# Two graph layers on one core: in blocks 1 to 7 TensorE's two sums are taken a step apart

## The edit

TensorE's `step` is split in two. Block 0 keeps the order A of k, E of k. In blocks 1 to 7 A of steps 0 and 1 come first, then E of step k is preceded by A of step k + 1; the last A of a block is followed by two E. ScalarE and VectorE copy A's sums ahead of their step 2 and E's ahead of their step 3 (before: both ahead of step 3). No computation and no buffer is added or taken away.

```diff
--- before.py
+++ after.py
@@ -29,6 +29,7 @@
 LOGITS, GATES, GATED, TANH, RESIDUAL, NORMED = 5, 6, 7, 8, 9, 11
 OWN = 7
 AHEAD = 4
+AHEAD_A = 2
 ONES = P
 SHIFT = 1.0 / 15.0
 FOLD = -1.0 / 240.0
@@ -773,7 +774,7 @@
             for whole, hi in ((Wsa_sb, Wsa_hi), (Wg_sb, Wg_hi)):
                 act.copy(hi[:, :, :], whole[:, :, :]).then_inc(s_oh, 1)
 
-            def high_parts(count):
+            def high_A(count):
 
                 after(act, s_q, count * TPB)
                 for c in range(KC):
@@ -782,6 +783,8 @@
                     else:
                         act.wait_ge(s_afu, (count + 1) * NT)
                     act.copy(otA_hi[:, c, :], accA[c][:, :]).then_inc(s_oh, 1)
+
+            def high_E(count):
                 for c in range(KC):
                     if c == 0:
                         act.wait_ge(s_sum, 2 * count + 2)
@@ -800,8 +803,10 @@
             def block_steps(p, slot):
                 n0 = p * NT + NT
                 for k in range(NT):
+                    if k == AHEAD_A:
+                        high_A(p)
                     if k == AHEAD - 1:
-                        high_parts(p)
+                        high_E(p)
                     step(n0 + k, flat(slB[:, bass.ds(p, 1), :]), slot, k)
                     for t in range(TPB):
                         if k == EPI[t] + GATES:
@@ -816,7 +821,8 @@
             with act.Fori(SLOTS - 1, NB - 1) as p:
                 block_steps(p, p - (SLOTS - 1))
             high(NB * NT, 0)
-            high_parts(NB - 1)
+            high_A(NB - 1)
+            high_E(NB - 1)
 
             def gates4(t):
                 act.wait_ge(s_lg4, t + 1)
@@ -1012,14 +1018,18 @@
                                          scalar=qsr[:, col:col + 1], in1=af[:, k % AF_SLOTS, :].bitcast(F32),
                                          op0=ALU.min, op1=ALU.mult).then_inc(s_em, 1)
 
-            def low_parts(count):
-
-                banks = [*zip(accA, (otA_hi, ) * KC, (otA_lo, ) * KC), *zip(accE, (otE_hi, ) * KC, (otE_lo, ) * KC)]
-                for k, (acc_ps, hi, lo) in enumerate(banks):
-                    c = k % KC
-                    dve.wait_ge(s_oh, 2 * KC * count + 3 + k)
-                    dve.tensor_tensor(lo[:, c, :], acc_ps[:, :], hi[:, c, :].bitcast(F32), ALU.subtract)\
+            def low_parts(count, first, acc_ps, hi, lo):
+
+                for c in range(KC):
+                    dve.wait_ge(s_oh, 2 * KC * count + 3 + first + c)
+                    dve.tensor_tensor(lo[:, c, :], acc_ps[c][:, :], hi[:, c, :].bitcast(F32), ALU.subtract)\
                         .then_inc(s_ol, 1)
+
+            def low_A(count):
+                low_parts(count, 0, accA, otA_hi, otA_lo)
+
+            def low_E(count):
+                low_parts(count, KC, accE, otE_hi, otE_lo)
 
             def logits(nt, t, qE=qE, qA=qA):
                 i = t % 2
@@ -1158,8 +1168,10 @@
             def block_steps(p):
                 n0 = p * NT + NT
                 for k in range(NT):
+                    if k == AHEAD_A:
+                        low_A(p)
                     if k == AHEAD - 1:
-                        low_parts(p)
+                        low_E(p)
                     step(n0 + k, k)
                     for t in range(TPB):
                         nt = p * TPB + t
@@ -1175,7 +1187,8 @@
             block_steps(0)
             with dve.Fori(1, NB - 1) as p:
                 block_steps(p)
-            low_parts(NB - 1)
+            low_A(NB - 1)
+            low_E(NB - 1)
             last = (NB - 1) * TPB
 
             def logits4(t):
@@ -1337,36 +1350,44 @@
             tile(NT, NT % 2)
 
 
-            def step(n, k, landed, start, stop, p):
-
-                i = k // PACK % XS_SLOTS
-                tile = xs[:, i, k % PACK, :]
-                hi = [tile[:, c * P:(c + 1) * P] for c in range(KC)]
-                lo = [tile[:, D + c * P:D + (c + 1) * P] for c in range(KC)]
+            def source(k):
+
+                tile = xs[:, k // PACK % XS_SLOTS, k % PACK, :]
+                return ([tile[:, c * P:(c + 1) * P] for c in range(KC)],
+                        [tile[:, D + c * P:D + (c + 1) * P] for c in range(KC)])
+
+            def step_A(n, k, landed, p):
+
+                hi, lo = source(k)
                 if k % PACK == 0:
-                    pe.wait_ge(s_xs[i], landed)
+                    pe.wait_ge(s_xs[k // PACK % XS_SLOTS], landed)
                 pe.wait_ge(s_af, n + 1)
-                a, eh, el = af[:, k % AF_SLOTS, :], ehi[:, k % EH_SLOTS, :], elo[:, k % EH_SLOTS, :]
+                a = af[:, k % AF_SLOTS, :]
                 for c in range(KC):
-                    if start and p is not None:
+                    if k == 0 and p is not None:
                         pe.wait_ge(s_ol, 2 * KC * p + 3 + c)
-                    pe.matmul(accA[c][:, :], hi[c], a, start=start, stop=False, skip_group_check=True)
-                    ins = pe.matmul(accA[c][:, :], lo[c], a, start=False, stop=stop, skip_group_check=True)
-                    if stop and c == 0:
+                    pe.matmul(accA[c][:, :], hi[c], a, start=(k == 0), stop=False, skip_group_check=True)
+                    ins = pe.matmul(accA[c][:, :], lo[c], a, start=False, stop=(k == NT - 1), skip_group_check=True)
+                    if k == NT - 1 and c == 0:
                         ins.then_inc(s_sum, 1)
                 ins.then_inc(s_afu, 1)
+
+            def step_E(n, k, p):
+
+                hi, lo = source(k)
+                eh, el = ehi[:, k % EH_SLOTS, :], elo[:, k % EH_SLOTS, :]
                 pe.wait_ge(s_ehi, n + 1)
                 for c in range(KC):
-                    if start and p is not None:
+                    if k == 0 and p is not None:
                         pe.wait_ge(s_ol, 2 * KC * p + 3 + KC + c)
-                    if start and p is None and c == 1:
+                    if k == 0 and p is None and c == 1:
                         pe.wait_ge(s_pl, 2 * NT)
-                    pe.matmul(accE[c][:, :], hi[c], eh, start=start, stop=False, skip_group_check=True)
+                    pe.matmul(accE[c][:, :], hi[c], eh, start=(k == 0), stop=False, skip_group_check=True)
                     pe.matmul(accE[c][:, :], lo[c], eh, start=False, stop=False, skip_group_check=True)
                 pe.wait_ge(s_elo, n + 1)
                 for c in range(KC):
-                    ins = pe.matmul(accE[c][:, :], hi[c], el, start=False, stop=stop, skip_group_check=True)
-                    if stop and c == 0:
+                    ins = pe.matmul(accE[c][:, :], hi[c], el, start=False, stop=(k == NT - 1), skip_group_check=True)
+                    if k == NT - 1 and c == 0:
                         ins.then_inc(s_sum, 1)
                 ins.then_inc(s_step, 1)
 
@@ -1388,7 +1409,8 @@
             pe.wait_ge(s_word, 2 * NT)
             pe.wait_ge(s_pl, 2 * (NT - 1))
             for k in range(NT):
-                step(k, k, 16 * (k // ROUND) + 16, k == 0, k == NT - 1, None)
+                step_A(k, k, 16 * (k // ROUND) + 16, None)
+                step_E(k, k, None)
                 if k == 0:
                     turn_pooled(NT - 1, (NT - 1) % 2)
                 if k == 8:
@@ -1407,7 +1429,9 @@
             def block_steps(p):
                 n0, c0 = p * NT + NT, p * per + per
                 for k in range(NT):
-                    step(n0 + k, k, c0 + 16 * (k // ROUND) + 16, k == 0, k == NT - 1, p)
+                    for lead in ((0, 1) if k == 0 else () if k == NT - 1 else (k + 1, )):
+                        step_A(n0 + lead, lead, c0 + 16 * (lead // ROUND) + 16, p)
+                    step_E(n0 + k, k, p)
                     for t in range(TPB):
                         if k == EPI[t]:
                             weights(p, p * TPB + t, t)
```

## The program it belongs to

```python
type_sum = adj @ x
attn_a = sigmoid(concat([type_sum, x], 1) @ Wa.T + ba)   # attn_b likewise
h = x @ W_sa
scores = (h @ a_sa[0, :Hd])[:, None] + (h @ a_sa[0, Hd:])[None, :]
e = where(adj != 0, exp(-leaky_relu(scores, 0.01)), 0.0)
x_a = (e / (sum(e, 1) + 1e-5)) @ h
x_b = adj @ (x @ W_gcnb) + b_gcnb
out = layernorm(x + sigmoid(attn_a * x_a + attn_b * x_b))
```

## Baseline

| what | value |
|---|---|
| median of 3 runs | 973.91 us (973.6 to 974.15) |
| profiled execution, its own time | 970.48 us |
| its span | 968.7 us, 17714 instructions |
| TensorE matmul busy | 936.2 us (97%) |
| VectorE, ScalarE, GpSimd busy | 706.2, 684.2, 507.6 us |
| mean granted TensorE clock | 0.997 |
| chain that ended last | TensorE 88% |

### One profiled run, no edit

One profiled execution on the slowest core, in us unless ns is written; L12 is line 12 of the kernel. 1 busy time (PEld: TensorE's weight loads), 2 busy tenths in 40 slices (PEclk: granted clock), 3 DMA queues, 4 the chain that ended last, 5 costly groups with the idle time before them and its releaser, 6 DMA issues.

```text
span 968.7 us, 17714 instructions
## 1 busy us (share of the span) xinstructions
PE 936.2 (97%) x4442; PEld 775.9 (80%) x4442; DVE 706.2 (73%) x1491; ACT 684.2 (71%) x1273; POOL 507.6 (52%) x671
## 2 busy tenths in 40 slices
PE   4889999999999999999999999999999999999996
PEld 3668888888888887888788888888888878888885
DVE  5488898988988764477668757748757765775784
ACT  6767666666663768877867777777787786777773
POOL 1233444444443555556556656656565655565655
PEclk9999999999999999999999999999999999999998
DMA  9999999888884154353444333333434242434322
GB/s 331 327 336 338 340 288 283 265 278 278 255 284 156 55 172 171 135 208 108 159 188 150 106 143 119 131 118 109 145 117 143 103 162 98 148 107 131 134 92 71
DMA packets 54042, 176.37 MB, mean 182 GB/s; under 512 B 6354, under 2 KB 20466, under 8 KB 45170
## 3 DMA queue, kind: packets, MB, share of 16 engines
q1 hardware_dynamic: 54002, 175.94, 53.6%
HBM read 159.12 MB, written 16.79 MB: 182 GB/s over the span
## 4 chain that ended last, share of the span: by engine, by line
PE 88%; DMA 2%; DVE 2%; issue 2%; POOL 2%; ACT 2%; SPq 2%; POOLq 0%; DVEq 0%; ACTq 0%
PE bank L1263 22%; PE bank L1364 11%; PE bank L1365 11%; PE bank L1368 11%; PE bank L1354 11%; PE bank L1353 11%; PE bank L1382 4%; PE bank L1252 3%; DMA raw<-in_adj_dram 2%; PE bank L1279 1%; POOL elo L572 1%; SPq L354 1%; PE bank L1271 1%; PE bank L1282 1%; DVE otE_lo L1021 1%
## 5 line engine op out<-in xcount | busy, mean ns | idle before, releaser
L572 POOL TENSOR_TENSOR elo<-em,ehi 128x512 fp32r<-128x512 f32 x256 | 338.4, 1322 | 258.1 <-ACT ehi L750 257.8
L1011 DVE SCALAR_TENSOR_TENSOR em<-bank,qsr,af 128x512 f32<-128x512 f32 x256 | 191.2, 749 | 178.8 <-ACT bank L741 173.9
L1263 PE MATMUL bank<-X,af 128*128 128x512 f32 x1024 | 251.7, 399 | 5.3 <-DVE X L860 4.6
L737 ACT ACTIVATE af<-adjw 128x512 fp32r (+1 forms) x256 | 161.7, 632 | 88.9 <-PE bank L1354 86.3
L1263 PEld LDWEIGHTS bank<-X,af 128*128 128x128 f32 x1024 | 189.3, 190 | 43.9 <-issue 5.3
L1364 PE MATMUL bank<-ehi,xs 128*128 128x512 f32 x512 | 201.0, 393 | 3.4 <-DVE otE_lo L1021 1.9
L1353 PE MATMUL bank<-af,xs 128*128 128x512 f32 x512 | 200.0, 391 | 0.2 <-DMA xs<-x_parts 0.2
L1354 PE MATMUL bank<-af,xs 128*128 128x512 f32 x512 | 199.5, 390 | 0.0
L1365 PE MATMUL bank<-ehi,xs 128*128 128x512 f32 x512 | 199.5, 390 | 0.0
L741 ACT ACTIVATE bank<-slB,nsr 128x512 f32 (+1 forms) x256 | 173.5, 678 | 7.3 <-DVE em L1011 7.3
L750 ACT CAST ehi<-em 128x512 fp32r<-128x512 f32 x256 | 155.8, 608 | 6.7 <-DVE em L1011 6.7
(11 more groups left out here) (144 smaller groups left out, 1036.3 us busy)
## 6 DMA issues: line engine op xcount, KB each, us to landing
raw<-in_adj_dram SPq DMA_DIRECT2D x128, 512.0 KB, 5.0
xs<-x_parts SPq DMA_DIRECT2D x64, 1024.0 KB, 5.0
x_parts<-x1p SPq DMA_DIRECT2D x32, 256.0 KB, 4.9
xe<-x_parts SPq DMA_DIRECT2D x32, 256.0 KB, 3.8
X_in<-in_x_dram SPq DMA_DIRECT2D x8, 512.0 KB, 8.7
xres<-in_x_dram SPq DMA_DIRECT2D x32, 128.0 KB, 3.6
adj_spill<-adjw SPq DMA_DIRECT2D x2, 2048.0 KB, 7.9
adjw<-adj_spill SPq DMA_DIRECT2D x2, 2048.0 KB, 9.3
```

The source lines that it names most:

```text
L572: pool.tensor_tensor(elo[:, k % EH_SLOTS, :], em[:, k % EM_SLOTS, :], ehi[:, k % EH_SLOTS, :].bitcast(F32), ALU.subtract).then_inc(s_elo, 1)
L737: act.activation(af[:, k % AF_SLOTS, :], chunk, ACT.Copy, bias=-ZERO).then_inc(s_af, 1)
L1011: dve.scalar_tensor_tensor(out=em[:, k % EM_SLOTS, :], in0=e1x[0 if first else k % 2][:, :], scalar=qsr[:, col:col + 1], in1=af[:, k % AF_ ...
L1263: ins = pe.matmul(bank[i][:, :], af0[:, unit, j * P:(j + 1) * P], X[:, unit * JU + j, :], start=(unit == 0 and j == 0), stop=(unit == UNIT ...
```

## Expected

It took TensorE to set the time in the second stage's eight blocks, at ten matmuls or 2.27 us a step. Savings of 3.9 - 0.3 + 0.45 = 4.05 us gave 969.9 us, between 968.5 and 971.6.

## On the chip

Change in run time: -0.52%.

The changed kernel takes 968.42 us (median of 6 runs, 967.96 to 969.24) against 973.67 us for the kernel before (6 runs, 972.93 to 974.15), measured together: a ratio of 0.9948, 95% interval 0.9939 to 0.9958. That is 5.25 us less, with an interval from 4.1 to 5.9 us. The profiled execution took 967.99 us, its span is 966.2 us.

The account below looks back on a forecast made before the run.

Parts of the forecast that it names:

- Six joints: Passages between second-stage blocks in the new order: 0.6 to 0.7 us saved at each, about 3.9 us.
- The first joint: Passage after block 0, in the old order: step 2 delays E's copies by some 1.3 us; 0.3 us charged.
- The end: After the last E: A's copies are done earlier, so the products come about 0.45 us sooner.
- The way to slower: Loads of xs in the blocks: half of 55 late by 0.5 us add 13.5 us, about 983 us; slower 0.04.

## Looking back

### Why the prediction was right, and where its sum was short

The prediction was 969.9 us, between 968.5 and 971.6, against 973.91 us; the time was 968.42 us, 5.25 us less than the 973.67 us of the kernel before beside it. That is 0.08 us under the range; by the ratio of the runs measured together, 973.91 x 0.9948, it is 968.85 us, inside it. The way was right, the size a little short. (A and E are the plain and the weighted sum, k is the step within a block, a joint the passage from one block to the next; ScalarE's step k is its `af`, exponential and `ehi` for that step.)

- **The main cause.** At each joint between blocks TensorE waited for the low part of E's sums (`otE_lo`), because only 0.91 us of A's matmuls stood ahead of the E that overwrites the banks, while ScalarE's copy and VectorE's rest of the first bank took about 1.3 us (from 476.34 to E's start at 477.71); this cost about 0.7 us at each joint. With A of k = 1 ahead of it as well, there are 1.81 us of cover and no wait. Shown by the halves: a kernel with this cover alone, all else as before, took 968.08 us against 974.03; one in which A's sums merely end an E earlier took 973.36 us, with the same waits as before.
- **Six joints, forecast 3.9 us.** They gave 6 x 0.72 = 4.3 us (a block fell from 79.14 to 78.42 us). The forecast allowed for E's copies being up to 0.2 us late; they start 0.03 us ahead of A of k = 0, as before. A's copies and step 2 of ScalarE fit in ahead of E's copies (475.84 to 478.79 us) with 0.23 us to spare. The allowance had no ground in the forecast's own figures either: with the data at 477.7 or at 477.9 us, E at 478.2 would not have waited.
- **The first joint, forecast a loss of 0.3 us.** The mechanism was right: after block 0, in the old order, step 2 makes E's copies about 1.0 us late. I had put some 1.3, with a step of 1.9 us by the sum of the means; in the trace the step holds ScalarE for 1.66 us (398.90 to 400.56), since the records of its operations overlap. The added cover of 0.91 us takes nearly all of the delay: from A of k = 0 at this joint to that at the next it is 79.26 us against 79.17 before, a loss of 0.1 us.
- **The end, forecast 0.45 us.** The first product after the last E came 0.50 us sooner (0.45 us after the last two E matmuls began, against 0.95), and the rest of the end was 0.11 us shorter.
- **The sum.** 4.3 - 0.1 + 0.5 + 0.1 = 4.8 us, against 4.05 forecast and 4.85 us in the traces, counted from a mark in block 0 that the change leaves alone to the end (585.99 against 581.14 us). The six joints make most of the difference, 0.4 us; the first joint gives 0.2 us of it and the end 0.15 us. The 5.25 us of the medians has an interval from 4.1 to 5.9 us, so what lies beyond the traces' 4.85 us is not told apart from its uncertainty.
- **The way to slower.** The fear was that the loads of `xs`, which now have three steps (6.8 us) and not four, come late. They landed in 5.0 us (at most 5.7; 5.0 and 5.9 before), and no matmul of the changed blocks waits for them in the trace. Nor do the two E in a row at a block's end wait for `ehi` or `elo`.
- **What the prediction did not see.** It took the parting of the copies (A's sums copied ahead of step 2 and E's ahead of step 3, and not both ahead of step 3) as half of a pair. It is not needed: the new order with the copies left together took 967.85 us and waits at no joint, and is 0.85 us shorter than the changed kernel in the trace. By itself the parting is harmful: with TensorE's old order the kernel took 980.54 us against 974.03, because ScalarE was in step 2 when E's sums were ready.

The Trainium skill advises to rotate independent groups of matmuls through different PSUM banks, so that the copying out of one overlaps the next group's matmuls (Perfetto Trace Analysis, section Matmuls). A and E had banks of their own already; the traces add how much had to stand in between here: against about 1.3 us of copying out, 0.91 us was too little and 1.81 us enough.

### What to carry to other kernels

Where one engine is full and only a reused accumulator makes it wait, compare two times: from the accumulator's last matmul to its banks being free, and the independent matmuls that stand between; if the second is shorter, move work between them until it isn't. Moving a side engine's copy ahead of its other work helps only if the data are there; check what that engine then runs at the moment when the critical copy becomes ready. When a change reorders two engines at once, time each half alone, since here one half was all of the gain and the other a cost.

### What the runs showed that was not expected

The wait at a joint cost TensorE more than its length: before, E of k = 0 began 0.43 us late (1.34 us and not 0.91 us after A), but the matmuls after it, which then followed after 0.33, 0.27 and 0.33 us and not 0.227 us, brought the loss at a joint to 0.68 us. The kernel in which only the copies are parted shows the same after a delay three times as long, 1.47 us (0.33, 0.26 and 0.34 us). The timeline of the kernel before at the joint, weight loads among it:

```profile
477.71 0.19 PEld L1364 LDWEIGHTS bank<-ehi,xs 128*128 128x128 f32 x1 [0.69 <-DVE otE_lo L1021]
...
478.04 0.40 PE L1365 MATMUL bank<-ehi,xs 128*128 128x512 f32 x1
...
478.30 0.19 PEld L1364 LDWEIGHTS bank<-ehi,xs 128*128 128x128 f32 x1 [0.30 <-DVE otE_lo L1021]
478.31 0.50 PE L1364 MATMUL bank<-ehi,xs 128*128 128x512 f32 x1
...
478.64 0.39 PE L1365 MATMUL bank<-ehi,xs 128*128 128x512 f32 x1
```

The weight load of the waiting matmul starts only with the matmul (477.71 for both; 478.30 and 478.31); where nothing waits it starts 0.23 us ahead (480.40 and 480.63 for the same E matmul of the changed kernel). That this makes the longer intervals is read from the records and not tested by itself. The weight load at 478.30 is a second wait, for the second bank of `otE_lo`.

GpSimd's waits changed their releaser and cost TensorE nothing, which waits for `elo` nowhere in blocks 1 to 7: `elo` waited 49.2 us in 24 places for TensorE's E products, where before it had waited for ScalarE's `ehi` (231.9 us, now 177.0).
